# Reordering the projection block of a two-attention kernel: compressed rows and keys ahead of the later query tiles

## The edit

The order of the steps of the first block changes on all five engines: the compressed rows (`gk`, `gv`, `ct`, `xt`, `h`, `relu`, `ck`, `cv`) and the split of the compressed keys stand ahead of the later query tiles. The gates' exponential moves to the front on ScalarE, their "+ 1" to GpSimd, and their reciprocal to the attention, one unit at a time. The fourth query write is issued behind the loads of unit 0, and the wait for both halves of the query writes at the block's end is taken out; a wait for the later half stands ahead of the loads for unit 4. The parts of tiles 2 and 3 lie in a buffer of their own, `late`, that shares its place with weights loaded later.

```diff
 TensorE, order of steps (each "-" and "+" line lists all of it)
-"K0", "KS0", "K1", "KS1", *q_pe[0], *q_pe[1], "ct0", "ct1", *q_pe[2], "h0", "h1", *q_pe[3], "ck", "cv"
+"K0", "KS0", "K1", "KS1", *q_pe[0], "ct0", "ct1", *q_pe[1], "h0", "h1", *q_pe[2], "ck", "cv", *q_pe[3]
 ScalarE (q: plain, r: rotated; h: high, m: middle part)
-"kh0", "kh1", *q_act[0], "km0", "km1", *q_act[1], "rh0", "rm0", *q_act[2], "rh1", "rm1", "relu0", "relu1",
-*q_act[3], "rh2", "rm2", "rh3", "rm3"
+"kh0", "kh1", "qh0", "km0", "km1", "qm0", "qh1", "rh0", "rm0", "relu0", "relu1", "qm1", "qh2", "rh1", "rm1",
+"qm2", "rh2", "qh3", "rm2", "qm3", "rh3", "rm3"
 VectorE
-"ke0", "ke1", "c0", "e0", "s0", "kl0", "kl1", "l0", "gk", "gv", *q_dve[1], "xt0", "xt1", *q_dve[2], *q_dve[3],
-"cka", "ckm", "ckh", "ckr", "ckmid", "cklo", "cva"
+"ke0", "ke1", "gk", "gv", "c0", "e0", "s0", "xt0", "xt1", "kl0", "kl1", "l0", *q_dve[1], *q_dve[2],
+"cka", "ckm", "ckh", "ckr", "ckmid", "cklo", "cva", *q_dve[3]
 GpSimd
-"vt0", "vt1", "rq0", "rq1", *q_pool[0], "rq2", *q_pool[1], "rq3", *q_pool[2], *q_pool[3]
+["vt0", "vt1"] + [x for i in range(4) for x in (f"rq{i}", *q_pool[i])]
...
@@ SyncE, project_a
                 for row, part in enumerate(K_PARTS):
                     sp.dma_start(A["Kc"][DA * row:DA * row + DA], cks[:, part]).then_inc(A["s_cmp"], 16)
-                write_queries(3)
 
                 sp.wait_ge(s_kd, 32)
                 load_unit(sp, I, S, A, 0)
+                write_queries(3)
                 sp.wait_ge(s_vs, 32)
                 sp.wait_ge(A["s_cmp"], 16 * 6)
                 sp.wait_ge(A["s_vc"], 16 * 2)
-                for f in range(2):
-                    sp.wait_ge(A["s_qd"][f], 32)
...
@@ ScalarE, behind the "vk" copies (before: ahead of the last rotated tile)
+                sc.wait_ge(dve.sem, dve.at(0, "g11"))
+                g = GT[:].rearrange("p u t c -> p (u t c)")
+                nc.scalar.activation(g, g, ACT.Exp, scale=-1.0).then_inc(s_gate, 1)
...
@@ VectorE, end of project_a
-                g = GT[:].rearrange("p u t c -> p (u t c)")
-                ve.wait_ge(s_gate, 1)
-                nc.vector.tensor_scalar(g, g, 1.0, None, ALU.add).then_inc(s_gate, 1)
-                ve.wait_ge(s_gate, 2)
-                nc.vector.reciprocal(g, g).then_inc(s_gate, 1)
...
@@ GpSimd, project_a
-                roped(0)
-                roped(1)
-                roped_parts(0)
-                roped(2)
-                roped_parts(1)
-                roped(3)
-                roped_parts(2)
-                roped_parts(3)
+                po.wait_ge(s_gate, 1)
+                g = GT[:].rearrange("p u t c -> p (u t c)")
+                nc.gpsimd.tensor_scalar(g, g, 1.0, None, ALU.add).then_inc(s_gate, 1)
+                for i in range(3):
+                    roped(i)
+                    roped_parts(i)
 
                 po.wait_ge(dve.sem, dve.at(0, "cva"))
                 po.wait_ge(s_w["mem"], 16)
                 for half in range(2):
                     nc.gpsimd.dma_start(A["Vc"][...], cv[:]).then_inc(A["s_vc"], 16)
+                roped(3)
+                roped_parts(3)
...
@@ SyncE, attention_a, load_c(u)
+                    if u == UA // 2:
+                        sp.wait_ge(A["s_qd"][1], 32)
                     load_compressed(sp, I, S, A, u)
...
@@ VectorE, attention_a
                     if tag == "fine" and i == len(A_FINE) - 1:
                         split_max(u)
+                        ve.wait_ge(A["s_gate"], 2)
+                        nc.vector.reciprocal(GT[:, u, :], GT[:, u, :]).then_inc(A["s_gate"], 1)
...
@@ GpSimd, attention_a, output(u, T)
                     po.wait_ge(s_rcp, n + 1)
+                    po.wait_ge(A["s_gate"], 3 + u)
```

More of the change, by code:

```diff
@@ L123, in sparse_buffers @@
         "s_qd": [sems(f"a_queries_written{f}") for f in range(2)],
+        "s_gate": sems("a_gate_steps"),
         "s_cmp": sems("a_compressed_keys_written"), "s_vc": sems("a_compressed_values_written"),
@@ L216, in project_a @@
         xnT = m.sb("p1_xnT", [P, 2, 2, GRP])
-        split = m.sb("p1_split", [P, 4, 6, GRP], BF16)
+        split = m.sb("p1_split", [P, 2, 6, GRP], BF16)
         ksplit = m.sb("p1_ksplit", [64, 2, 3, GRP], BF16)
@@ L255, in project_a @@
         s_kd = sems("p1_keys_written")
-        s_gate = sems("p1_gate_steps")
+        s_gate = A["s_gate"]
         s_cls = sems("p1_cleared")
@@ L260, in project_a, with parts @@
         pe = Steps(sems("p1_pe_steps"), ["T00", "T01", "T10", "T11", "TM00", "TM01", "TM10", "TM11",
-                                         "K0", "KS0", "K1", "KS1", *q_pe[0], *q_pe[1], "ct0", "ct1", *q_pe[2],
-                                         "h0", "h1", *q_pe[3], "ck", "cv"])
+                                         "K0", "KS0", "K1", "KS1", *q_pe[0], "ct0", "ct1", *q_pe[1], "h0", "h1",
+                                         *q_pe[2], "ck", "cv", *q_pe[3]])
         act = Steps(sems("p1_act_steps"), ["T00", "T01", "T10", "T11", "vk00", "vk01", "vk10", "vk11",
-                                           "kh0", "kh1", *q_act[0], "km0", "km1", *q_act[1], "rh0", "rm0",
-                                           *q_act[2], "rh1", "rm1", "relu0", "relu1", *q_act[3], "rh2", "rm2",
-                                           "rh3", "rm3"])
+                                           "kh0", "kh1", "qh0", "km0", "km1", "qm0", "qh1", "rh0", "rm0",
+                                           "relu0", "relu1", "qm1", "qh2", "rh1", "rm1", "qm2", "rh2", "qh3", "rm2",
+                                           "qm3", "rh3", "rm3"])
         dve = Steps(sems("p1_dve_steps"), ["g00", "g01", "g10", "g11", "kc0", "ks0", "ka0", "kc1", "ks1", "ka1",
[L268 to L272, removed]
+                                           "ke0", "ke1", "gk", "gv", "c0", "e0", "s0", "xt0", "xt1", "kl0", "kl1",
+                                           "l0", *q_dve[1], *q_dve[2],
+                                           "cka", "ckm", "ckh", "ckr", "ckmid", "cklo", "cva", *q_dve[3]])
+        pool = Steps(sems("p1_pool_steps"), ["vt0", "vt1"] + [x for i in range(4) for x in (f"rq{i}", *q_pool[i])])
         def bank(n):
             return psum[:, n, :]
+        def parts(i):
+            return split[:, i] if i < 2 else G["late"][:, i - 2]
         TM_BANK, Q_BANK, CT_BANK, H_BANK = 4, [4, 6, 2, 6], 0, 4
@@ L337, in write_queries @@
                     sp.dma_start(S["qd"][:, f * P:f * P + P, GRP * n:GRP * n + GRP].rearrange("s p t -> p s t"),
-                                 split[:, i]).then_inc(A["s_qd"][f], 16)
+                                 parts(i)).then_inc(A["s_qd"][f], 16)
                 write_queries(0)
@@ L397, in queries @@
                         last.then_inc(pe.sem, 1)
[L398 to L402, removed]
+                te.wait_ge(act.sem, act.at(0, "vk01"))
+                te.wait_ge(dve.sem, dve.at(0, "g01"))
+                queries(0)
                 for kind in range(2):
@@ L410, in _ @@
                     last.then_inc(pe.sem, 1)
-                queries(2)
+                te.wait_ge(act.sem, act.at(0, "vk11"))
+                te.wait_ge(dve.sem, dve.at(0, "g11"))
+                queries(1)
                 te.wait_ge(s_w["comp"], 11 * 16)
@@ L416, in _ @@
                                      start=True, stop=True).then_inc(pe.sem, 1)
-                te.wait_ge(dve.sem, dve.at(0, "s1"))
-                queries(3)
+                te.wait_ge(dve.sem, dve.at(0, "ks1"))
+                queries(2)
                 te.wait_ge(act.sem, act.at(0, "relu0"))
@@ L426, in _ @@
                 last.then_inc(pe.sem, 1)
+                te.wait_ge(dve.sem, dve.at(0, "s1"))
+                queries(3)
             @block.scalar
@@ L447, in key_part, with plain_high, plain_middle, roped_high @@
                         nc.scalar.copy(ksplit[:, n, part, :], (kcos, kres)[part][:, n, :]).then_inc(act.sem, 1)
-                def plain(i):
+                def plain_high(i):
                     sc.wait_ge(pe.sem, pe.at(0, f"Q{i}"))
-                    nc.scalar.copy(split[:, i, 0, :], bank(Q_BANK[i])).then_inc(act.sem, 1)
+                    nc.scalar.copy(parts(i)[:, 0, :], bank(Q_BANK[i])).then_inc(act.sem, 1)
+                def plain_middle(i):
                     sc.wait_ge(dve.sem, dve.at(0, f"e{i}"))
-                    nc.scalar.copy(split[:, i, 1, :], qres[:, i % 2, :]).then_inc(act.sem, 1)
-                def roped(i):
+                    nc.scalar.copy(parts(i)[:, 1, :], qres[:, i % 2, :]).then_inc(act.sem, 1)
+                def roped_high(i):
                     sc.wait_ge(pool.sem, pool.at(0, f"rq{i}"))
-                    nc.scalar.copy(split[:, i, 3, :], tcos[:, i % 2, :]).then_inc(act.sem, 1)
+                    nc.scalar.copy(parts(i)[:, 3, :], tcos[:, i % 2, :]).then_inc(act.sem, 1)
+                def roped_middle(i):
                     sc.wait_ge(pool.sem, pool.at(0, f"re{i}"))
```

(73 more changed lines are left out.)

## What the kernel has to compute

```python
x = x + attn_a(layernorm(x))       # (4, 1024, 256); the change is in here
x = x + ffn(layernorm(x))
x = x + attn_b(layernorm(x))
x = x + ffn(layernorm(x))

def attn_a(x):                     # 8 key heads x 4 query heads each, depth 8
    q, k, v = split(x @ w_qkv)
    ck = relu(blocks16(k + k_pos) @ k_cw1 + k_cb1) @ k_cw2 + k_cb2   # compressed keys
    cv = relu(blocks16(v + v_pos) @ v_cw1 + v_cb1) @ v_cw2 + v_cb2   # compressed values
    c_out = softmax(mask(q @ ck.T)) @ cv
    idx = top8(softmax(mean_over_4_heads(q @ ck.T)))                 # blocks to look at
    f_out = softmax(mask(rope(q) @ rope(k)[idx].T)) @ v[idx]
    s_out = softmax(window64(rope(q) @ rope(k).T)) @ v
    g = sigmoid(x @ w_gate + b_gate)
    return (g[0] * c_out + g[1] * f_out + g[2] * s_out) @ w_out
```

## Where the time went without the edit

| what | us |
|---|---|
| time, median of 3 runs | 798.9 |
| lowest, highest | 798.36, 799.88 |
| the profiled execution's own time | 801.28 |
| its span (slowest core) | 799.7 |
| spans of the 8 cores | 788.2 to 799.7 |
| TensorE busy | 659.7 (82%) |
| VectorE busy | 506.8 (63%) |
| ScalarE busy | 388.9 (49%) |
| GpSimd busy | 112.5 (14%) |

### One profiled run, no edit

One profiled execution on the slowest core, in us unless ns is written; L12 is line 12 of the kernel. 1 busy time (PEld: TensorE's weight loads), 2 busy tenths in 40 slices (PEclk: granted clock), 3 DMA queues, 4 the chain that ended last, 5 costly groups with the idle time before them and its releaser, 6 DMA issues. The chain is left out here.

```text
span 799.7 us, 19898 instructions; the slowest of 8 cores (788.2 to 799.7 us)
## 1 busy us (share of the span) xinstructions
PE 659.7 (82%) x6504; PEld 360.1 (45%) x6504; DVE 506.8 (63%) x1142; ACT 388.9 (49%) x715; POOL 112.5 (14%) x217
## 2 busy tenths in 40 slices
PE   2980457999999999999999988679765799998767
PEld 2430323545545454554544433268643355453246
DVE  3475798677878778787876652145453977772042
ACT  1233500456666666666666667522132056666611
POOL 3144740020210202021020202100200000000000
PEclk9875567689999999999999999989966799999969
DMA  7745340311322332332210000062003203000000
GB/s 181 151 124 131 78 75 16 76 45 21 56 50 50 68 84 60 79 57 51 50 39 4 2 4 1 2 149 48 1 0 101 64 2 77 16 2 2 1 0 27
DMA packets 29201, 40.89 MB, mean 51 GB/s; under 512 B 11136, under 2 KB 21728, under 8 KB 27520
## 3 DMA queue, kind: packets, MB, share of 16 engines
q1 hardware_dynamic: 29040, 39.59, 23.1%
q0 software_dynamic: 64, 0.03, 0.1%
HBM read 29.14 MB, written 5.77 MB: 44 GB/s over the span
## 5 line engine op out<-in xcount | busy, mean ns | idle before, releaser
L1109 ACT ACTIVATE A_probs<-A_psum 128x512 f32<-128x512 f32 x384 | 222.5, 597 | 134.3 <-PE A_psum L1012 54.7
L1191 DVE TENSOR_REDUCE A_max<-A_psum 128x1 f32<-128x512 f32 (+3 forms) x304 | 187.6, 652 | 53.2 <-PE A_psum L938 30.9
L933 PE MATMUL A_psum<-K,Q 128*128 128x512 bf16 (+3 forms) x384 | 114.6, 344 | 11.3 <-DVE A_max L1191 9.1
L1012 PE MATMUL A_psum<-Q,K 128*128 128x512 bf16 x256 | 98.0, 386 | 14.9 <-ACT A_probs L1109 14.2
L2260 DVE TENSOR_REDUCE B_max<-B_psum 128x1 f32<-128x512 f32 x128 | 81.0, 684 | 23.0 <-PE B_psum L2108 21.9
L2242 ACT ACTIVATE B_probs<-B_psum 128x512 f32<-128x512 f32 x128 | 72.0, 596 | 44.1 <-PE B_psum L2108 43.2
L1052 PE MATMUL A_psum<-A_probs,Vf 128*32 128x256 f32 x1024 | 72.7, 390 | 0.0
L933 PEld LDWEIGHTS A_psum<-K,Q 128*128 128x128 bf16 x384 | 33.7, 98 | 63.9 <-issue 50.3
L2108 PE MATMUL B_psum<-B_Kb,B_Q 128*128 128x512 bf16 (+3 forms) x128 | 46.2, 361 | 8.9 <-PEq L1758 5.9
L1012 PEld LDWEIGHTS A_psum<-Q,K 128*128 128x128 bf16 x256 | 24.5, 97 | 50.7 <-issue 41.7
L2108 PE MATMUL B_psum<-B_Q,B_Kb 128*128 128x512 bf16 (+3 forms) x128 | 42.6, 339 | 5.5 <-ACT B_probs L2242 4.9
(11 more groups left out here) (283 smaller groups left out, 1125.7 us busy)
## 6 DMA issues: line engine op xcount, KB each, us to landing
Q<-qd SPq DMA_DIRECT2D x48, 128.0 KB
Q<-A_biasT SPq DMA_DIRECT2D x8, 512.0 KB, 4.3
qd<-p_split SPq DMA_DIRECT2D x4, 768.0 KB, 4.3
Qc<-qd SPq DMA_DIRECT2D x48, 64.0 KB
B_Dk<-in_b_dk SPq DMA_DIRECT2D x8, 384.0 KB
K<-kd SPq DMA_DIRECT2D x48, 48.0 KB
B_Q<-qbd SPq DMA_DIRECT2D x24, 64.0 KB, 2.2
X<-in_x SPq DMA_DIRECT2D x4, 256.0 KB, 4.6
```

Source lines behind the costliest of these rows:

```text
L933: last = nc.tensor.matmul(o[:, g, :], Q[p][:, 0, g0 + g, P * t:P * t + P], K[p][:, 0, PAD + lo:PAD + lo + n], start=(g == 0), stop=True, s ...
L1012: last = nc.tensor.matmul(out, K[p][:, 0, PAD + P * kt:PAD + P * kt + P], Q[p][:, 0, 2 * gp:2 * gp + 2, 2 * P * T:2 * P * (T + 1)], start= ...
L1109: nc.scalar.activation(probs[:, k % NP, :], psum[:, SCORE_BANK + k % 2, :], ACT.Exp, scale=SCALE_A).then_inc(s_p, 1)
L1191: op = nc.vector.reduce_max(dst, src[:, 0:ng * n].rearrange("p (g k) -> p g k", g=ng), AX)
```

## A guess before measuring

The prediction took SyncE's queue to bound the first block and TensorE the attention: 798.9 us, less 4.1 for the block's earlier end, plus 1.2 for the reciprocals, gives 796.0 us, range 792.5 to 799.0.

## On the chip

New time over old: 0.985, so faster.

| what | before | changed |
|---|---|---|
| time, median, us | 798.9 | 787.7 |
| ratio of the times, 95% interval | | 0.985 (0.983 to 0.988) |
| span of the slowest core, us | 799.7 | 785.3 |
| median over the 8 cores, us | 791.6 | 784.7 |
| start of the second block, median over the 8 cores, us | 76.2 | 68.6 |

The account below looks back on a forecast made before the run.

Parts of the forecast that it names:

- the queue sets the block's end: First block: no compute engine ends last; SyncE's queue of query writes, key writes and unit 0's loads ends it at 77.0 us.
- an earlier end is handed on nearly whole: Second block: its opening is serial too, so the first block's 4.1 us shift should reach the total nearly whole.
- tile 1's low part comes 2.9 us earlier: First block, query tile 1: its steps on ScalarE and GpSimd precede tile 2's, so the query loads end near 60.1 us.
- the key writes 4.1 us earlier: First block, SyncE's queue: writes of compressed keys start near 60.6 us, and the block ends 4.1 us earlier.
- tile 2's low part would no longer hold the queue: First block, third query write: tile 2's low part is ready when the query loads end, where before it waited until 63.6 us.
- doesn't change the block's end: First block's end: the fourth query write, 0.6 us with its gap, only moves behind the unit loads; no write is waited for.
- The charge of 1.2 us for the reciprocals: Attention: eight reciprocals of 0.62 us, 5.0 us in all, between a unit's maxima and the next; 1.2 us charged as cost.
- The base of the sum: Whole kernel: the 798.9 us of the kernel before, from which the forecast subtracted its gain and added its charge.
- The feared slow ending: First block and attention: GpSimd's serial tiles leave 0.5 us gain, all 5.0 us of reciprocals count: 803.4 us; slower by over 0.2%: 0.11.

Follow-up runs that it names:

- second comparison: The changed kernel itself, unaltered, measured once more against the kernel before on another chip: 787.4 us against 794.2, ratio 0.992 (0.990 to 0.993).

## Review

### Why the prediction was right about the path and wrong about the size

The forecast was 796.0 us (792.5 to 799.0), from 798.9 - 4.1 + 1.2; the kernel took 787.7. The main cause of the gain is that SyncE's queue, which sets the end of the first block, gets its work in order and early: tile 1's and tile 2's parts and the compressed keys. The second block begins 7.6 us earlier (76.2 to 68.6 us, median over the cores; 69.7 in a second profile), and the median core's span falls by 6.9 us (791.6 to 784.7).

- **That the queue sets the block's end, and that an earlier end is handed on nearly whole, was right.** In seven comparisons with the kernel before, with the second block beginning between 69.2 and 77.3 us, the median core's span followed it within 1 us.
- **That tile 1's low part comes 2.9 us earlier, and the key writes 4.1 us earlier, was the step that failed most.** On a core with the full clock in both kernels it was 5.6 us (54.6 to 49.0) and 7.5 us (63.5 to 55.9). In the old order ScalarE took the high part of tile 1's rotated values at 49.6 us, behind two parts of tile 2, though their sum was ready at 44.8; in the new one it takes it at 45.0, and GpSimd gives back another 1.0 us. I had worked from the rows of core 7, where TensorE had a clock of 0.81 from 24 to 50 us and gave a tile's eight products in 4.49 us; on five of the other cores they take 3.70. So I put tile 2's high part, which goes ahead of tile 1's last parts on ScalarE, too late. How much of the miss this explains is not shown: no kept trace has the new order with that clock from 24 us on.
- **That tile 2's low part would no longer hold the queue was right.** In the old kernel the third query write waited for it until 62.3 us; in the changed one it is ready at 55.1, before the queue is free at 55.3. The forecast gave this and the keys together 1.2 us, and it was 1.9 (7.5 less 5.6). The margin of 0.3 us is in part luck: nothing in the forecast fixed it that closely.
- **That each half of the reordering needs the other was not said.** The forecast priced tile order and early keys together. With only the tile order changed in the kernel before, the median span stays (+0.3 us), and with only the tile order put back in the changed kernel, it is 1.0 us above before. With only the keys' split put back behind tile 3, 2.2 us of the change's 6.5 (median span, second comparison) go. With the tile order alone, TensorE waits for the compressed rows' copies, its granted clock falls to 0.50 for 3 us, tile 1 gains 1.5 us instead of 5.6, and the queue, free at 60.8 us, waits for the keys until 64.2. With the keys early and the tiles in the old order, the keys are ready at 57.7 us and the queue comes to them at 65.2. The gates' exponential and "+ 1" were moved back in no run; in the kernel before only the fourth write could wait for what stood behind them, and its tile was ready at 67.0 us, while the queue was busy until 68.1.
- **That moving the fourth write "doesn't change the block's end" was wrong by about 1.2 us.** With the kernel before changed only in the block's end, the median span fell by 1.2 us. The wait for the query writes, taken out with it, was no part of that: on core 4 the second block began 0.6 us behind the last issue with the wait and 0.5 without. Behind that write of 768 KB the six query loads take 3.61 us to issue on core 4, and 2.10 without it. In the changed kernel this makes up for the key writes, which take 6.22 us to issue there instead of 4.65. The Trainium skill, in "Perfetto Trace Analysis", section "DMA Instruction — HWDGE (DVE, Sync)", says that the profiled span of such an instruction is the wait for the descriptor generator and the generating, and not the movement. The traces agree as far as they go: the same six loads are issued in 2.10 to 3.61 us by what stands ahead of them.
- **The charge of 1.2 us for the reciprocals was too much.** They were put at 0.62 us each and took 0.745, 6.0 in all, but with one reciprocal in the first block instead the median span was 0.7 us lower and the slowest core 0.6 us higher: they cost 0 to 0.7 us.
- **The base of the sum was not a clean one.** Of the 11.2 us about 4 are not the program's. In the profiled run of before, cores 6 and 7 had a mean clock of 0.903 and 0.895 and ended at 796.7 and 799.7 us, the other six at 788 to 792. On another chip, with no such pair in the runs compared, the same change gave 794.2 to 787.4 us, 7 us. For the four timed runs of before, whose cores weren't kept, this is read from their times (798.4 to 799.9, near the 800.3 of runs with such a pair and not the 794.7 of those without), and not shown. Even without it the gain is 7 us, and the forecast of 2.9 too small.

The feared slow ending (the tiles, one after the other on GpSimd, hold back tile 2 and the queue) is in neither profile of the changed kernel. With the tiles interleaved as before such a delay did come, at +1.0 us: tile 2's low part was ready at 64.6 us.

### What to carry to other kernels

Where one queue issues everything in a fixed order, write down for each of its entries when its data are ready; the end moves only when the latest of them in turn moves, so price reorderings together and not one by one. Take durations for such a sum from a core with the usual clock, not from the slowest one, and look at the spans by core before taking the slowest core's time as the base. A large write just ahead of loads that end a stage costs time even if nobody waits for it: put it behind them.

### What the runs showed of the hardware

A lower clock can hit just one pair of neighbouring cores: in the kernel before, cores 6 and 7 had a granted clock of 0.81 both from 24 to 50 and from 150 to 180 us, cores 4 and 5 of the same die 1.00 in both. Runs with such a pair had a slowest core 5.5 us later in the median (800.3 against 794.7).

A reordering can cost TensorE its clock. With only the tile order changed, TensorE waited 2.67 and 0.88 us for copies on core 4, and its granted clock was then 0.50 (1.2 GHz, the lower of its two levels) from 45 to 48 us; a tile's eight products took 5.17 us instead of 3.70. In the kernel before it waited 1.71 us at that place on the same core and kept 1.00.

A VectorE copy can be stretched by GpSimd. The two copies of the compressed rows took 1.28 us in the kernels before and changed, and 2.24 us where a GpSimd subtraction ran at the same time (42.4 to 43.7 us, only the tile order changed). The Trainium skill, "SBUF — State Buffer", section "Who interferes with whom", says that such a copy can want the port pair that the two engines share, and that the one that comes second is blocked for the other's whole instruction; the trace agrees in kind.

Six small writes of the keys took 4.6 to 4.7 us to issue where the queue had been idle for 3 to 4 us (keys' split behind tile 3), and 5.6 to 6.2 us right behind a write of 768 KB (changed kernel), over the eight cores.
